# A block's Gelu ahead of a tile's high half on ScalarE, the low half a slot later on VectorE, and GpSimd's waiting sum behind the state tile's steps

### What does this kernel compute?

```python
x = x + _L0(x, zX, zY, zR)        # five-point Laplacian and a product x*(1-x)
x = x + _L1(x, id1, ...)          # layernorm(x + relu(x@Wd+bd)@Wu + bu)*g + b, weights picked by id
x = x + _L2(x, id2, ...)          # the same form, other weights
# _L3: h = ln(gelu(z@W1+b1), g1, be1) (512 -> 2048); phi = ln(h@W2+b2, g2, be2) (2048 -> 512)
for l in range(16):
    a = sigmoid(alpha)[l]
    s = (1-a)*s + a*phi[l]
    if (l+1) % 4 == 0:            # "mix" layers: ckpt is the state two layers back
        s = ln(gelu(concatenate([s, ckpt], -1) @ Wt + bt), gt, bet)
    s_list.append(s)
x = x + stack(s_list)
```

### Which lines change?

ScalarE does a block's Gelu, copy and square (`hidden`) first in a slot, and a tile's high half behind it; before, the high half came first. VectorE writes the tile's low half one slot later, and SyncE starts the transpose one slot later. GpSimd does the state tile's steps first in a slot, and `XG` behind them. The bias column `dnb` of the down product gets two semaphores of its own, so that it is no longer counted with the up product's bias. No arithmetic changes.

```diff
--- before.py
+++ after.py
@@ -207,8 +207,7 @@
 
 def ubr_loads(w):
 
-    rows = min(w + 1, 2 * SEEDED_UP)
-    return 16 * (3 * rows + 2 * (w + 1 - rows))
+    return 16 * (w + 1 + min(w + 1, 2 * SEEDED_UP))
 
 
 def seeds_of(q):
@@ -330,6 +329,7 @@
 
         xin_ld = sem("xin_ld")
         raw_ld, vec_ld, vec1_ld, ubr_ld = sem("raw_ld"), sem("vec_ld"), sem("vec1_ld"), sem("ubr_ld")
+        dnb_ld = [sem("dnb_ld0"), sem("dnb_ld1")]
         tr_done, xhi_done, xlo_done = sem("tr_done"), sem("xhi_done"), sem("xlo_done")
         wc_hi, wc_lo = sem("wc_hi"), sem("wc_lo")
         thi_done, tlo_done = sem("thi_done"), sem("tlo_done")
@@ -458,7 +458,7 @@
                     wait(sp, us_done, (w - 2 * SEEDED_UP) * NT)
                     sp.dma_start(ub[:, :], up_b[w % 2][bass.ds(i, 1)].to_broadcast([P, D])).then_inc(ubr_ld, 16)
                 sp.dma_start(dnb[:, w % 2:w % 2 + 1], dn_b[w % 2][bass.ds(i, 1)].rearrange("a p -> p a"))\
-                    .then_inc(ubr_ld, 16)
+                    .then_inc(dnb_ld[w % 2], 16)
 
             def turn(t, m, j):
 
@@ -568,7 +568,7 @@
             for g in sorted(SLOT):
                 if 0 <= g - 1 < NQ:
                     turn_hidden(g - 1)
-                for e in SLOT[g]:
+                for e in SLOT.get(g - 1, ()):
                     if e[0] == "T":
                         event(e)
                 for e in SLOT[g]:
@@ -701,7 +701,7 @@
             for row in (ubs1, btr[:, :]):
                 pool.memset(row, 0.0).then_inc(s_zero, 1)
             for g in sorted(SLOT):
-                for kinds in (("XG",), ("T",), ("SA", "PA", "PB", "MN", "MB"), ("U",), ("LP", "UD")):
+                for kinds in (("SA", "PA", "PB", "MN", "MB"), ("XG",), ("U",), ("LP", "UD")):
                     for e in SLOT[g]:
                         if e[0] in kinds:
                             event(e)
@@ -795,7 +795,7 @@
                     w, i, cols = 2 * m + y_, DOWN[e[1:]], tile_cols(j)
                     z = fp[:, BANK[e], 0:cols.stop - cols.start]
                     act.wait_ge(dn_done, i + 1)
-                    act.wait_ge(ubr_ld, ubr_loads(w))
+                    act.wait_ge(dnb_ld[w % 2], 16 * (w // 2 + 1))
                     act.activation(z, z, ACT.Relu, bias=dnb[:, w % 2:w % 2 + 1], scale=1.0 / WS).then_inc(relu_done, 1)
                     act.wait_ge(relu_done, i + 1)
                     if w == 1:
@@ -841,7 +841,7 @@
                 wait(act, xt_ld[i % 2], 16 * (i // 2))
                 copy(hl[:, i % 2, 0], turn_src(t, m, j), thi_done)
 
-            def early(e):
+            def halve(e):
                 if e[0] == "T":
                     turn(*e[1:])
 
@@ -861,10 +861,10 @@
             for g in sorted(SLOT):
                 if 0 <= g + 1 < NQ and is_seeded(g + 1):
                     seed(g + 1)
-                for e in SLOT[g]:
-                    early(e)
                 if 0 <= g < NQ:
                     hidden(g)
+                for e in SLOT[g]:
+                    halve(e)
                 for e in SLOT[g]:
                     event(e)
 
```

### What did one profiled run look like?

How to read it: one execution, slowest core, us unless ns; L and a number is a source line. 1 busy time by engine, 2 the same in 40 slices (tenths; PEclk the granted TensorE clock), 3 DMA queues, 4 the chain that set the end, 5 groups by cost and what they waited for, 6 DMA issues and landing times. The chain is left out here.

```text
span 1818.1 us, 25804 instructions
## 1 busy us (share of the span) xinstructions
PE 1664.0 (92%) x7522; PEld 739.9 (41%) x7522; DVE 1294.1 (71%) x2017; ACT 933.5 (51%) x2079; POOL 854.6 (47%) x1087
## 2 busy tenths in 40 slices
PE   3779899888999999999899998999899999999997
PEld 1334344333344434444344443434344443444443
DVE  7897778677776867687666876868677686777533
ACT  4544444565554555555555555556555465555441
POOL 2434546454544646355443654636454464544212
PEclk9989999999999999999999999999999999999999
DMA  8164565876555465655556455565656456565422
GB/s 301 47 139 93 99 137 112 181 138 146 104 107 120 111 151 110 152 117 107 127 102 150 111 123 112 113 153 116 151 104 131 91 116 151 110 127 110 87 55 52
DMA packets 555268, 221.23 MB, mean 122 GB/s; under 512 B 503490, under 2 KB 520162, under 8 KB 552440
## 3 DMA queue, kind: packets, MB, share of 16 engines
q1 hardware_dynamic: 552576, 212.24, 54.9%
q10 hardware_dynamic: 2552, 7.34, 1.0%
HBM read 80.04 MB, written 16.78 MB: 53 GB/s over the span
## 5 line engine op out<-in xcount | busy, mean ns | idle before, releaser
L1133 PE MATMUL hp<-w1s,x3t 128*128 128x512 f16 x3072 | 717.1, 384 | 33.1 <-ACT hp L712 33.1
L1148 PE MATMUL phi<-w2s,late 128*128 128x512 f16 x3072 | 712.7, 382 | 5.1 <-DVE w2s L874 5.1
L1133 PEld LDWEIGHTS hp<-w1s,x3t 128*128 128x128 f16 x3072 | 302.3, 99 | 408.1 <-issue 55.8
L585 POOL TENSOR_TENSOR tiny<-tiny 128x1 f32<-128x1 f32 x544 | 260.7, 481 | 417.8 <-DVE tiny L878 279.8
L1148 PEld LDWEIGHTS phi<-w2s,late 128*128 128x128 f16 x3072 | 302.4, 99 | 375.2 <-issue 18.4
L874 DVE SCALAR_TENSOR_TENSOR late<-hp,late 128x512 f16<-128x512 f32 x256 | 174.8, 683 | 165.5 <-ACT late L726 165.5
L720 ACT ACTIVATE hp<-hp 128x512 f32<-128x512 f32 x256 | 148.7, 581 | 203.9 <-PE hp L1133 203.0
L712 ACT ACTIVATE hl<-xr 128x512 f16<-128x512 f32 x120 | 75.3, 628 | 335.0 <-DVE xr L874 324.2
L712 ACT ACTIVATE late<-hp 128x512 f16<-128x512 f32 x256 | 152.8, 597 | 142.2 <-DMA late<-late 135.9
L874 DVE SCALAR_TENSOR_TENSOR xr<-y,tiny,xr 128x512 f32<-128x512 f32 x128 | 142.4, 1113 | 92.7 <-issue 90.7
L585 POOL TENSOR_TENSOR xr<-x,vec 128x512 f32<-128x512 f32 x64 | 87.2, 1363 | 214.4 <-DVE y L874 195.6
(11 more groups left out here) (140 smaller groups left out, 1673.6 us busy)
## 6 DMA issues: line engine op xcount, KB each, us to landing
xin<-in_x SPq DMA_DIRECT2D x16, 1024.0 KB
out<-xr SPq DMA_DIRECT2D x48, 256.0 KB, 3.1
wraw<-in_L_cond_W SPq DMA_DIRECT2D x32, 256.0 KB, 3.2
xin<-in_x SPq DMA_DIRECT2D x32, 252.0 KB
wraw<-in_L_cond_down_w SPq DMA_DIRECT2D x16, 256.0 KB, 2.8
wraw<-in_L_cond_up_w SPq DMA_DIRECT2D x16, 256.0 KB, 3.3
vec<-in_L_cond_ln_g SPq DMA_DIRECT2D x16, 256.0 KB, 3.8
vec<-in_L_cond_ln_b SPq DMA_DIRECT2D x16, 256.0 KB, 5.1
```

The lines of the kernel that those rows point to most:

```text
L585: pool.tensor_tensor(out_, a, b, op).then_inc(done, 1)
L1133: last = pe.matmul(h, x3t[:, u, k, j * P:(j + 1) * P], w1s[:, v, k, cols], start=False, stop=(k == NT - 1 and u == 1), skip_group_check=is ...
L1148: last = pe.matmul(phi[:, n % 2], ht[:, q % 4, u, k], w2s[:, v, NT * fc + k], start=(fc == 0 and k == 0 and t == 0), stop=(fc == FB - 1 an ...
```

### How long did it take before?

| what | value |
|---|---|
| time, median of 2 runs | 1821.65 us (1821.28 to 1822.02) |
| the profiled execution, its time and span | 1819.83 us, 1818.1 us |
| granted TensorE clock, mean | 0.974 |
| TensorE matmul busy | 1664.0 us, 92% of the span, 7522 matmuls |
| VectorE busy | 1294.1 us, 71% |
| ScalarE busy | 933.5 us, 51% |
| GpSimd busy | 854.6 us, 47% |
| transpose into `ft`, issue to landing | 3.0 us median, 10.2 us longest |
| ScalarE idle before a high half `hl`, released by VectorE's `xr` (from 130 us on) | 324.2 us in 84 waits |
| ScalarE idle before a high half `hl`, released by the transposes into `x3t`, `ft` (from 130 us on) | 47.4 us in 11, 19.6 us in 7 |

### Did it help?

Change in run time: +4.0%.

The changed kernel takes 1894.17 us (median of 2 runs, 1893.76 to 1894.58) against 1821.65 us before. The ratio is 1.0398, with a 95% interval of 1.0353 to 1.0443: slower by 4%, outside the forecast range of 1768 to 1828 us and on the other side.

What follows compares the result with a forecast made beforehand. The prediction took TensorE to bound the kernel, with time to come only from its idle stretches. From 1821.65 us it took a 43 us gain and added 20 us of price: about 1799 us, range 1768 to 1828 us.

Steps and rivals of the forecast that it cites:

- The bias seeds of `hp`: TensorE's 33.1 us of waits for ScalarE's seeds, late through `xr`, go: about 33 us gained.
- The 5 us that were added for slow matmuls behind such gaps: On TensorE, a matmul group right after a gap took 4.03 us against 2.75 us: 5 us more gain.
- TensorE's waits for VectorE's `zs`: Of these 16.5 us of waits on TensorE, a part, say 5 us, goes too.
- Each down product of the second adapter: Later low half and transpose, landing near 1136.1, cost each about 1 us, 15 us over the layers.
- the sum: Second adapter's landing time: low half 0.7 us, about 0.5 us until the issue, 3.0 us of flight.
- The first adapter's waits: Its down product already waits 2.26 us; that stays or grows slightly, 5 us in all.
- GpSimd's new order, the state tile's roots ahead of the waiting sum: On GpSimd, the order matches VectorE's better, but its roots have slack: nothing gained.
- The way to the other side that was named: Some 28 down products wait 2 to 3 us each: 70 us against 43, about 1848 us; slower by over 2% 0.06.

### Why was the prediction wrong?

The measured change is +72.5 us (1894.17 against 1821.65 us). It is a loss less a gain, and both were measured. The moves on ScalarE, VectorE and SyncE, without GpSimd's, made the kernel 1947.44 us, slower by 126 us. GpSimd's new order takes 53 us of that back; alone, on the kernel before, it brought 46 us (1775.57 us).

The main cause of the loss is that the last transpose before a down product lands too late. Such a product needs both halves of its tiles in `ft`: ScalarE writes the high half, VectorE the low half, and SyncE starts the transpose of both. TensorE's waits for the transposes into `ft` grew from 32.9 to 113.3 us, and the same 348 matmuls behind them were busy 117.3 instead of 88.5 us, as many run at the low clock after the gap (behind one such gap the granted clock was 0.50, which is 1.2 GHz). Roughly half of the 126 us is the transpose's place in SyncE's queue: one slot later it stands behind the loads and stores of the slot. At one product of the second adapter it started 3.99 us after the low half was written, behind four small loads and another transpose. With loads and stores put behind the transposes again, that was 0.30 us, the wait at one such product was 1.35 us against 3.83 us, and the kernel took 1829.72 us, 64.5 us less. The reverse case shows the same queue: with SyncE's old order put back alone, the next hidden block's transpose stood behind one whose low half wasn't written, its own low half ready at 1142.73 and its start at 1148.94 us, and the kernel took 1856.47 us. The page "DMA: Bandwidth & Descriptors" of the Trainium skill, section "Anatomy of one DMA — SWDGE (gpsimd) path", says that a transfer's semaphore wait happens on the issuing sequencer before dispatch and not on the DMA engines. The section tells of DMAs that GpSimd starts; this last case, where a wait held back the next start on SyncE, agrees with it.

The steps of the prediction, one by one:

- The bias seeds of `hp` were late because ScalarE stood before a high half until VectorE's `xr` was there, and these waits were to go, 33 us. Wrong. It was right that ScalarE would no longer wait for VectorE's `xr`: 324.2 us became 10.4 us. But the waits of its high halves for a buffer of `hl` grew, from 47.4 to 70.9 us for transposes into `x3t` and from 19.6 to 50.5 us for those into `ft`, and the seeds stand behind these now. TensorE's seed waits fell from 33.1 to 26.3 us only. The 5 us that were added for slow matmuls behind such gaps came where they were booked: the matmuls into `hp` were busy 710.1 instead of 717.1 us.
- TensorE's waits for VectorE's `zs` were to shrink by 5 us. Right, and more so: they went from 16.5 us to nothing.
- Each down product of the second adapter was to wait about 1 us, 15 us in all, as the low half now follows the next block's. They waited 47.9 us, and their matmuls were busy 60.0 instead of 41.3 us. This is the step that failed most. It had the later low half, but not SyncE's queue: the sum took 0.5 us from the low half to the start of the transpose, a term for which no row was given (0.03 us at that place before), and it was 3.99 us, because the loads of the slot now stand ahead. It also took 0.7 us for the low half and 3.0 us of flight, where this product had 1.38 and 4.49 us. Where the loads were put behind again, these products waited 15.9 us in all, close to the 15 us of the sum.
- The first adapter's waits were to stay or grow slightly, 5 us in all. Wrong: they grew from 32.9 to 65.4 us, and with the loads put behind they were still 55.9 us. The late transposes hold both buffers longer: at one of its products the high half stood 7.53 us for a buffer, its seed made TensorE stand 3.90 us, and the product then stood 3.89 us.
- GpSimd's new order, the state tile's roots ahead of the waiting sum, was to give nothing, as its roots have slack. Wrong: alone it brought 46 us. The state tile's roots have slack; the adapter's root behind them has none, and VectorE's waits before `xr` fell from 90.7 to 31.2 us. This gain hides part of the miss: without it the kernel took 1947.44 us.
- The way to the other side that was named, half a slot longer at each down product because the two buffers chain the delays, is the kind of loss that came: 2 to 3 us each was said, and 80.4 us over 29 products is 2.8 us. But the loads in SyncE's queue were no part of it. It was given a chance of 6% for a loss over 2%, which was far too low.

How the remaining loss divides isn't settled. The kernel with loads and stores behind is 54 us above the one with GpSimd's order alone. That holds ScalarE's order, the later low half, the chain of the two buffers, the bias column's own semaphores, and what the experiment's own later loads cost, and no run took these apart. With SyncE's old order put back under the other moves the kernel took 1856.47 us, still 81 us above the one with GpSimd's order alone; this too doesn't price the later low half by itself, as SyncE then stands before it. And the moves don't add up: on the kernel before, SyncE's alone made 1994.12 us and ScalarE's with the semaphores 1913.97 us, yet with VectorE's the three made 1947.44 us. VectorE's move was never tried alone.

### What carries over to other kernels?

When a step moves by a slot, look at every queue it passes through and list what stands ahead of it there in the new slot; a DMA that went behind a few small loads started 3.99 us after its data was ready here, against 0.30 us with the loads behind it. A wait that a reordering removes can have a second reason close behind it (here the two buffers), so ask what the engine will wait for next before the whole wait is booked as a gain. And an engine with slack can still hold a short step that has none: look at the shortest step behind a waiting one, not at the engine's busy share.

### What was not expected of the hardware?

Small loads whose source is picked by an index cost SyncE more than their own 0.33 to 0.37 us: from the start of the first of four to the start of the transpose behind them 2.56 us passed (1174.47 to 1177.03), and 1.26 us without a record stood before the first (1173.21 to 1174.47). Which part of this is the index isn't shown. Moving nothing but the start of the transposes a slot later cost 172 us, with the same instructions.
